# A GNN layer and a mixture of experts: statistics one tile ahead, loads in order of need, one spread for the top score, gathers behind the flag alone

**Profile.** One profiled execution on the slowest core, in us unless ns is written; L12 is line 12 of the kernel. 1 busy time (PEld: TensorE's weight loads), 2 busy tenths in 40 slices (PEclk: granted clock), 3 DMA queues, 4 the chain that ended last, 5 costly groups with the idle time before them and its releaser, 6 DMA issues.

```text
span 644.1 us, 9921 instructions
## 1 busy us (share of the span) xinstructions
PE 564.9 (88%) x3125; PEld 421.6 (65%) x3125; DVE 380.1 (59%) x819; ACT 226.5 (35%) x588; POOL 282.7 (44%) x371
## 2 busy tenths in 40 slices
PE   0883799999999999977884999999999999999780
PEld 0872455555555555557774988888888888888430
DVE  3787789699889899979966122222222222222297
ACT  1463344844333333305532333333333333333100
POOL 2303777777776777229434233333333333331100
PEclk9995699999999999997965999999999999999955
DMA  8864988999988899422256399999999999994198
GB/s 246 302 267 144 311 310 313 351 396 315 312 310 290 305 312 310 168 88 117 98 184 206 99 312 342 344 321 319 337 320 333 307 340 333 316 328 164 43 360 355
DMA packets 58968, 175.97 MB, mean 273 GB/s; under 512 B 10303, under 2 KB 27095, under 8 KB 58419
## 3 DMA queue, kind: packets, MB, share of 16 engines
q1 hardware_dynamic: 38995, 95.90, 42.4%
q0 software_dynamic: 17680, 79.05, 34.4%
q10 hardware_dynamic: 2256, 0.56, 0.5%
HBM read 160.84 MB, written 24.45 MB: 288 GB/s over the span
## 4 chain that ended last, share of the span: by engine, by line
PE 72%; DVE 13%; issue 5%; DMA 4%; POOL 2%; ACT 2%; ACTq 1%; DVEq 0%; POOLq 0%; SPq 0%
PE bank L1490 28%; PE bank L1671 14%; PE bank L1638 13%; PE bank L1645 9%; PE duo L1417 4%; DMA ring<-edge_rows,si 2%; DVE xs L1181 2%; POOL ring L532 2%; DVE ring L950 2%; DVE aggw L929 1%; PE bank L1592 1%; DVE bns L653 1%; DVE ring L796 1%; DVE xs L1069 1%; DVE aggw L673 1%
## 5 line engine op out<-in xcount | busy, mean ns | idle before, releaser
L1490 PE MATMUL bank<-ring,ohr 128*128 128x390 f32 x628 | 210.7, 497 | 4.1 <-DVE ring L796 3.9
L532 POOL DMA_INDIRECT ring<-edge_rows,si x157 | 157.2, 1001 | 80.1 <-PE bank L1490 34.7
L1490 PEld LDWEIGHTS bank<-ring,ohr 128*128 128x128 f32 x628 | 119.8, 192 | 90.3 <-issue 7.6
L796 DVE TENSOR_TENSOR ring<-ring,duo 128x780 f32<-128x780 f32 x157 | 147.7, 964 | 1.2 <-ACT duo L1258 1.2
L595 POOL DMA_INDIRECT y<-ring,so x32 | 32.6, 1017 | 157.7 <-DVE ring L1090 150.2
L1083 DVE TENSOR_SCALAR ring<-bank,bT 128x128 f32<-128x128 f32 x64 | 22.2, 351 | 109.4 <-PE bank L1645 107.0
L1417 PE MATMUL duo<-ident,ring 128*128 128x128 f32 x312 | 48.8, 298 | 18.8 <-DVE ring L950 9.2
L1090 DVE TENSOR_SCALAR ring<-bank,slot_v 128x384 f32<-128x384 f32 x32 | 19.8, 618 | 74.9 <-PE bank L1671 74.9
L1417 PEld LDWEIGHTS duo<-ident,ring 128*128 128x128 f32 x312 | 39.4, 155 | 22.0 <-DVE ring L950 11.3
L1247 ACT ACTIVATE ohr<-iota_p,ndm 128x128 f32<-128x128 f16 x157 | 49.7, 387 | 6.7 <-DVE flags L761 6.7
L1638 PE MATMUL bank<-ring,aggw 128*128 128x128 f32 x384 | 46.4, 278 | 0.0
(11 more groups left out here) (221 smaller groups left out, 752.2 us busy)
## 6 DMA issues: line engine op xcount, KB each, us to landing
aggw<-in_L_ffn_W SPq DMA_DIRECT2D x16, 768.0 KB, 4.6
aggw<-in_L_ffn_Wl SPq DMA_DIRECT2D x16, 768.0 KB, 9.7
aggw<-in_L_ffn_W SPq DMA_DIRECT2D x32, 256.0 KB, 6.0
ring<-y SPq DMA_DIRECT2D x9, 768.0 KB, 6.4
ring<-in_L_ffn_W SPq DMA_DIRECT2D x8, 768.0 KB, 4.8
ring<-in_L_ffn_Wl SPq DMA_DIRECT2D x8, 768.0 KB, 10.0
hres<-in_L_ffn_W SPq DMA_DIRECT2D x8, 768.0 KB, 4.8
hres<-in_L_ffn_Wl SPq DMA_DIRECT2D x8, 768.0 KB, 10.3
```

What stands on the lines that cost most here:

```text
L532: g.indirect_dma_start(ring[:, j % SLOTS * FX:(j % SLOTS + 1) * FX], None, h_dram, bass.IndirectOffsetOnAxis(si[:, j:j + 1], 0), bounds_ch ...
L796: v.tensor_tensor(G[:, k, :, 1:DX], G[:, k, :, 1:DX], w.unsqueeze(2).broadcast_to([P, H, D1]), ALU.mult).then_inc(mult_done, 1)
L1490: ins = T.matmul(pair(g, i), ohr[:, j % SLOTS, :], G[:, j % SLOTS, i * HH:(i + 1) * HH, 1:DX], start=(j == GROUPS[g]), stop=(j == GROUPS[g ...
```

**Old kernel.**

- median of 3 runs: 647.42 us (647.40 to 647.75)
- profiled execution: 645.89 us, span 644.1 us
- granted TensorE clock, mean: 0.932 of full speed
- PE / DVE / ACT / POOL busy: 88% / 59% / 35% / 44% of the span
- first normalised tile ready: 12.6 us
- first gather: 57.12 us

**Computes.**

```python
x = x + gnn(layernorm(x), W_fc, attn_l, attn_r, W_res, src, dst)   # x: 1250 x 768, 20000 edges, sorted by dst
x = x + ffn(layernorm(x)[None], gate_w, W1, b1, W2, b2, W3, b3, Wl, bl)[0]   # 32 experts, top 2

def gnn(h, ...):                       # 12 heads of 64
    hh = h.reshape(n, 12, 64)
    ft = einsum('nhd,ed->nhe', hh, W_fc)
    a1, a2 = einsum('nhd,hd->nh', ft, attn_l), einsum('nhd,hd->nh', ft, attn_r)
    e = leaky_relu(a1[src] + a2[dst], 0.2)
    ee = exp(e - segment_max(e, dst)[dst])
    alpha = ee / segment_sum(ee, dst)[dst]
    agg = segment_sum(alpha[:, :, None] * ft[src], dst)
    res = einsum('nhd,ed->nhe', hh, W_res)
    return relu((res + agg).reshape(n, 768))
```

**Patch.** SyncE now issues the second tile of x and `attn_r` ahead of the edges, and nine weight and bias loads move from ScalarE's queue to SyncE's, behind the edges' columns. ScalarE runs a square root on a constant ahead of its loads, and an exponential on zeros after the last row copy. VectorE makes a tile's statistics (`stats`) one tile before it normalises it (`norm1`), with the small tiles doubled. Copies of the gate, biases and `bd1` go to ScalarE. The range of the targets is turned and tested two tiles before the stage's end; the range of the scores comes from two matmuls against a broadcast column and two reductions, in place of four transposes, four reductions and a spread. `compare(2)` and `compare(3)` move behind the flag, into the edge stage; the first eight sums use four banks in place of two. The gathers no longer wait for `a2s`.

```diff
         SPRE = 8
+        assert SPRE == 8 and AB[SPRE - 1][1] <= OC[2][0]
...
 
             return range(SPRE + b, SPRE + b + 1) if b < SBATCH else ()
+
+        def sum_bank(k):
+
+            return banks[(0, 1, 4, 5)[k % 4] if k < SPRE else k % 2]
 
         def groups_by(b):
...
+        def load_attn(eng, k, w):
+
+            with nc.allow_non_contiguous_dma(reason="attention vectors as columns"):
+                for b in range(2):
+                    eng.dma_start(at[D * b:D * b + D, :, k, b], w.rearrange("(c b) e -> b e c", b=2)[b])\
+                        .then_inc(gnnw_in, 16)
...
             load_x(0)
+            load_x(1)
+            sp.wait_ge(gnnw_zeroed, 2)
+            load_attn(sp, 1, attn_r)
             sp.wait_ge(edges_zeroed, 2)
             for k, a in enumerate((src, dst)):
...
-            for t in range(1, NT):
+            for t in range(2, NT):
                 load_x(t)
...
+            for b in range(2):
+                sp.dma_start(bdn[D * b:D * b + D, 1, D * b:D * b + D], W_res).then_inc(small_in, 16)
+            sp.dma_start(gate_n[:, :], gate_w).then_inc(small_in, 16)
+            for k, w in enumerate((b1, b2, b3)):
+                sp.dma_start(bn[:, k, :], w).then_inc(small_in, 16)
+            for r in range(3):
+                sp.dma_start(bln[r * NX:(r + 1) * NX, :], bl).then_inc(small_in, 16)
             sp.wait_ge(dm_out, 32)
             for k, (lo, hi) in enumerate(OC):
...
+            g.memset(eps[:, :], LN_EPS).then_inc(eps_ready, 1)
             g.memset(at[:, :, :, :], 0.0).then_inc(gnnw_zeroed, 1)
...
             pool.wait_ge(flag2_ready, 1)
             with pool.If(pool.value_load(flags[0:1, 1:2]) < 1):
                 pool.wait_ge(si_ready, 1)
-                pool.wait_ge(a2s_ready, 1)
                 pool.wait_ge(h_out, 16 * NT)
                 for j in range(NE):
...
-            def norm(t, xin, hout, var_ready, sd_ready, done):
+            def stats(t):
+                dve.wait_ge(x_in[t], 16 if t < NT - 1 else 32)
                 for i in range(2):
-                    link(v.bn_stats(bns[:, i, :], xin[:, i * F // 2:(i + 1) * F // 2]))
-
-                dve.wait_ge(done, t)
-                link(v.bn_aggr(mv[:, :], bns[:, :, :]))
-                v.tensor_scalar(ve[:, :], mv[:, 1:2], LN_EPS, None, ALU.add).then_inc(var_ready, 1)
-                dve.wait_ge(sd_ready, t + 1)
-                link(v.reciprocal(rstd[:, :], sd[:, :]))
-                v.tensor_scalar(hout, xin if len(hout.shape) == 2 else xin.rearrange("p (q c) -> p q c", c=C6),
-                                mv[:, 0:1], rstd[:, 0:1], ALU.subtract, ALU.mult).then_inc(done, 1)
+                    link(v.bn_stats(bns[:, i, :], base[:, t, i * F // 2:(i + 1) * F // 2]))
+                if t >= 2:
+
+                    dve.wait_ge(h_ready, t - 1)
+                link(v.bn_aggr(mv[:, t % 2, :], bns[:, :, :]))
+                v.tensor_scalar(ve[:, t % 2:t % 2 + 1], mv[:, t % 2, 1:2], LN_EPS, None, ALU.add).then_inc(var1_ready, 1)
 
             def norm1(t):
-                dve.wait_ge(x_in[t], 16 if t < NT - 1 else 32)
+                dve.wait_ge(sd1_ready, t + 1)
+                link(v.reciprocal(rstd[:, t % 2:t % 2 + 1], sd[:, t % 2:t % 2 + 1]))
                 if t >= 2:
 
                     dve.wait_ge(h_turned, t - 1)
-                norm(t, base[:, t], ht[t % 2], var1_ready, sd1_ready, h_ready)
+                v.tensor_scalar(ht[t % 2], base[:, t], mv[:, t % 2, 0:1], rstd[:, t % 2:t % 2 + 1], ALU.subtract, ALU.mult)\
+                    .then_inc(h_ready, 1)
...
+            stats(0)
+            stats(1)
             norm1(0)
...
+            stats(2)
             norm1(1)
+
+            dve.wait_ge(bd_turned, 1)
+            v.tensor_copy(bd0[:, :, :], banks[4][:, 0:P].rearrange("p (b e) -> p b e", b=2)).then_inc(bd_ready, 1)
+            dve.wait_ge(bd_ready, 1)
+            v.tensor_copy(bdx[:, :, 0:2 * D1].rearrange("p c (b e) -> p c b e", b=2)[:, :, :, 1:D1],
+                          bd0[:, :, :].unsqueeze(1).broadcast_to([P, C6, 2, D])).then_inc(bda_ready, 1)
+            dve.wait_ge(bda_done, 1)
+            bda = banks[5][:, 0:4 * C6].rearrange("p (c k b) -> p c k b", c=C6, k=2)
+            v.tensor_copy(bdx[:, :, 0:2 * D1:D1], bda[:, :, 0, :]).then_inc(bda_ready, 1)
+            v.tensor_copy(bdx[:, :, 2 * D1:2 * DX], bda[:, :, 1, :]).then_inc(bda_ready, 1)
+
             dve.wait_ge(edges_turned, 1)
             link(v.tensor_copy(sd_t[:, :, :], banks[0][:, 0:2 * ETP].rearrange("p (k t) -> p k t", k=2)))
             dve.sem_inc(first_taken, 1)
             v.tensor_copy(si[:, :], sd_t[:, 0, :]).then_inc(si_ready, 1)
-
-            dve.wait_ge(bd_turned, 1)
-            v.tensor_copy(bd0[:, :, :], banks[0][:, 0:P].rearrange("p (b e) -> p b e", b=2)).then_inc(bd_ready, 1)
-            v.tensor_copy(bd1[:, :], banks[0][:, P:2 * P]).then_inc(bd_ready, 1)
-            dve.wait_ge(bd_ready, 2)
-            v.tensor_copy(bdx[:, :, 0:2 * D1].rearrange("p c (b e) -> p c b e", b=2)[:, :, :, 1:D1],
-                          bd0[:, :, :].unsqueeze(1).broadcast_to([P, C6, 2, D])).then_inc(bda_ready, 1)
-            dve.wait_ge(bda_done, 1)
-            bda = banks[2][:, 0:4 * C6].rearrange("p (c k b) -> p c k b", c=C6, k=2)
-            v.tensor_copy(bdx[:, :, 0:2 * D1:D1], bda[:, :, 0, :]).then_inc(bda_ready, 1)
-            v.tensor_copy(bdx[:, :, 2 * D1:2 * DX], bda[:, :, 1, :]).then_inc(bda_ready, 1)
-
+            stats(3)
+            norm1(2)
 
             dve.wait_ge(first_spread, 1)
...
+            stats(4)
+            norm1(3)
 
...
-            for t in range(3, NT):
+            for t in range(4, NT):
+                if t + 1 < NT:
+                    stats(t + 1)
                 norm1(t)
-                if t == NT - 2:
-                    dve.wait_ge(const_ready, 1)
-                    compare(0)
-
-            compare(1)
-            dve.wait_ge(dd_ready, NG)
-            v.tensor_reduce(red[:, 2:3], dd[:, :], AX.X, ALU.max).then_inc(red_ready, 1)
-            v.tensor_reduce(red[:, 3:4], dd[:, :], AX.X, ALU.min).then_inc(red_ready, 1)
+                if t == 6:
+                    dve.wait_ge(dd_ready, NG)
+                    v.tensor_reduce(red[:, 2:3], dd[:, :], AX.X, ALU.max).then_inc(red_ready, 1)
+                    v.tensor_reduce(red[:, 3:4], dd[:, :], AX.X, ALU.min).then_inc(red_ready, 1)
+
+            dve.wait_ge(const_ready, 1)
+            compare(0)
...
-            compare(2)
-
-            dve.wait_ge(small_turned, 1)
-            v.tensor_copy(gateT[:, :, :], banks[1][:, 0:C6 * NX].rearrange("p (c n) -> p c n", c=C6))\
-                .then_inc(smallT_ready, 1)
-            v.tensor_copy(bT[:, :, :, :].rearrange("p k c n -> p (k c n)"),
-                          banks[1][:, C6 * NX:C6 * NX + 3 * HC * NX]).then_inc(smallT_ready, 1)
-            compare(3)
+            dve.wait_ge(red_turned, 1)
+            for i, op in enumerate((ALU.max, ALU.min)):
+                ins = v.tensor_reduce(r4[0:1, i:i + 1], banks[0][0:1, i * P:(i + 1) * P], AX.X, op)
+            link(ins)
+            v.tensor_scalar(over[0:1, 0:1], r4[0:1, 0:1], P - 0.5, None, ALU.is_gt)
+            link(v.tensor_scalar(over[0:1, 1:2], r4[0:1, 1:2], -0.5, None, ALU.is_lt))
+            link(v.tensor_tensor(over[0:1, 2:3], over[0:1, 0:1], over[0:1, 1:2], ALU.max))
+            compare(1)
 
             dve.wait_ge(ft_ready, 4 * NT)
             v.tensor_reduce(red[:, 0:1], ftx[:, :, :, 0], AX.XY, ALU.max).then_inc(red_ready, 1)
...
-            dve.wait_ge(red_turned, 1)
-            for i, op in enumerate((ALU.max, ALU.min, ALU.max, ALU.min)):
-                ins = v.tensor_reduce(r4[0:1, i:i + 1], banks[0][0:1, i * P:(i + 1) * P], AX.X, op)
-            link(ins)
-            dve.sem_inc(top_ready, 1)
-            v.tensor_tensor(over[0:1, 0:1], r4[0:1, 0:1], r4[0:1, 1:2], ALU.subtract)
-            v.tensor_copy(over[0:1, 1:2], r4[0:1, 2:3])
-            link(v.tensor_scalar(over[0:1, 2:3], r4[0:1, 3:4], -1.0, None, ALU.mult))
-            link(v.tensor_tensor(over[0:1, :], over[0:1, :], limit[0:1, :], ALU.is_gt))
-            link(v.tensor_reduce(over1[0:1, :], over[0:1, :], AX.X, ALU.max))
-            v.tensor_copy(flags[0:1, 1:2], over1[0:1, :]).then_inc(flag2_ready, 1)
             dve.wait_ge(top_spread, 1)
-            link(v.tensor_copy(a_top[:, :], banks[1][:, 0:1]))
+            v.tensor_reduce(a_top[:, :], duo[:, 0, 0:P], AX.X, ALU.max)
+            link(v.tensor_reduce(r4[0:1, 2:3], duo[0:1, 0, P:2 * P], AX.X, ALU.min))
+            link(v.tensor_tensor(r4[0:1, 3:4], a_top[0:1, :], r4[0:1, 2:3], ALU.subtract))
+            v.tensor_scalar(flags[0:1, 1:2], r4[0:1, 3:4], MAX_RANGE, over[0:1, 2:3], ALU.is_gt, ALU.max)\
+                .then_inc(flag2_ready, 1)
             link(v.tensor_scalar(m_all[:, :, :], a2, a_top[:, 0:1], None, ALU.add))
...
                     sums(k)
+                compare(2)
                 for k in range(3):
...
```

(165 more changed lines are left out.)

**Effect.** The edit saved 1.2% of the run time.

The changed kernel takes 638.43 us (median of 4 runs, 637.85 to 639.87) against 647.41 us before (median of 4, 646.90 to 647.75); the ratio is 0.9881, with a 95% interval of 0.9862 to 0.9899. The profiled execution took 639.87 us, with a span of 638.1 us and a mean granted clock of 0.923.

What follows compares the result with a forecast made beforehand. VectorE's serial work ahead of the edge loop was taken to gate the first gather. Flag and gather 12.5 us earlier, near 44.6 us, less about 1 us for a compare, leaves 11.5 us: 635.9 us, range 632.3 to 640.0 us.

Steps and rivals of the forecast that it cites:

- The start: Ahead of the tile loop: table load first and two tiles of statistics ahead ready the first normalised tile about 4.5 us sooner.
- The tile loop: VectorE's normalising of tiles: statistics one tile ahead hide a 0.27 us square-root wait per tile, about 2 us over the stage.
- the weight copies: Ahead of the edge loop: the weight copies stop waiting for slower loads, perhaps 1 us.
- The flag: Ahead of the first gather's flag: two compares moved out, bias copies to ScalarE, fewer row reductions; together about 5 us.
- The stores of the edge rows should just keep up: Edge-row stores ahead of the first gather: claimed to keep pace with the earlier flag; nothing taken off for them.
- its way to a slower time: Stores queue behind broadcast loads, gathers start no earlier than 57.12 us, compares add 2.9 us: 650.3 us; slower chance 0.03.
- A compare in the third batch: Edge loop: the compare put into the third batch, where VectorE has little idle time, gives back about 1 us.
- The edge loop's first batches wait for gathers: Start of the edge loop: batches wait for gathers (4.51 us in the chain), so most of the 12.5 us reaches the end.
- the saved table load: Start of the edge loop: the 1.28 us table load is gone from there, but the gathers cover it.

**Why the prediction held, and where its sum was off.**

The time, 638.43 us, lies in the range of 632.3 to 640.0 us and on the side that was forecast, but the gain is 9.0 us and not 11.5 us. The main cause of the gain: VectorE reaches the flag 12.05 us sooner, and the first gather, which stands behind the flag, is issued at 47.47 us in place of 57.12 us. From there on the edge stage runs at the pace of the gathers, one every 1.30 us, so a microsecond won ahead of the first gather is won at the last one, less what delays gathers on the way. The shares of the flag, by undoing parts on the chip: with all small loads ahead of the first square root again, the flag came 5.0 us later; with the statistics no longer one tile ahead, 3.2 us later; with both undone, 8.2 us later. The remaining 3.9 us (55.52 against 51.64 us) are the rest of the change, which was not split further.

- *The start: about 4.5 us.* Right: the first normalised tile was ready at 7.75 us instead of 12.59 us, as the table load now stands at 0.78 us and not at 10.18 us, behind fifteen loads. With the loads first again the tile was ready at 12.68 us.
- *The tile loop: about 2 us from a wait of 0.27 us per tile, and 1 us from the weight copies.* Right mechanism, undersized: a tile follows the next 2.28 us later, and 2.64 us with the head start undone, so 0.36 us per tile; undoing it moved the flag by 3.2 us. The wait of 1.28 us that VectorE had ahead of the weight copies is gone from the trace too; what that alone was worth was not tried.
- *The flag: about 5 us, in all 12.5 us.* The sum was 12.05 us, but that it came so close is in part luck. The two head starts brought 8.2 us, where 6.5 us were forecast; all the rest, weight copies and flag, brought 3.9 us, where 6 us were forecast. The trace shows one place where the flag's term went: VectorE no longer sets the pace at the end of the first stretch, but waits there 0.78 us for TensorE and 1.38 us for ScalarE's last row copy. Two compares of 2.9 us, put back ahead of the flag, moved it by only 2.2 us.
- *The stores of the edge rows should just keep up.* This is the step that failed: the stores were put at no cost. The first gather waited for the last row store, which took 5.72 us from its issue to landing, behind 5 MB of broadcast loads and nine other stores in the same queue. The change starts the stores 4.8 us sooner but the loads ahead of them only 0.6 us sooner, and the stores' median landing rose from 4.4 to 11.5 us. With two of the four broadcast loads issued behind the stores, the median landing fell from 11.5 to 5.6 us, the last store landed in 2.7 us, and the first gather came at 45.55 us, 1.89 us behind the flag. In the changed kernel it is 4.00 us behind it, so the stores cost 2.1 us. The Trainium skill, page "DMA: Bandwidth & Descriptors", section "Queues, rings and completion order", says that each DMA engine consumes a queue's descriptors in ring order; the landing times with and without the loads in front fit that, though order was not tried apart from the load on the DMA engines. The prediction had this queue, and compares that lengthen the edge loop by 2.9 us, as its way to a slower time: both came true in part, at 2.1 and 2.0 us, and took back only a third of what was won at the flag.
- *A compare in the third batch gives back about 1 us, as VectorE has little idle time there.* The cost was 2.0 us, for both compares and by another way: each held up the gather beside it (1.80 and 2.20 us instead of 1.00). From the first gather to the last, it takes 207.54 us with the compares in the edge stage and 205.60 us with them put back ahead of the flag; it was 205.53 us before the change. With them put back the kernel took 636.49 us, 0.9830 of the kernel before on the same chip, against 0.9881 for the change as it stands.
- *The edge loop's first batches wait for gathers, so most reaches the end, and the saved table load does not.* Right: the first weighing came 11.59 us earlier (68.54 to 56.95 us), in part because the table load, which ended at 68.28 us before, no longer stands ahead of it. The second batch came 7.85 us earlier, the last gather 7.64 us. But the forecast sum took nothing off for what does not reach the end, other than the 1 us for the compare.

So 12.05 us at the flag, less 2.1 us for the stores and 0.3 us more between flag and gather (1.60 us before the change, 1.89 us now; not looked into), leave 9.65 us at the first gather; less 2.0 us for the compares, 7.64 us at the last. The median says 9.0 us. The stretch behind the last gather scatters by 3.8 us between executions (379.3 to 383.1 us), so the difference of 1.4 us is not put down to the change, and it is luck that the median lies nearer the forecast than the last gather does. In the first 120 us of that stretch the mean granted TensorE clock was 0.83 of full speed in the changed kernel's execution, 0.86 in that of before and 0.84 to 0.87 in the other five. But the execution at 0.84 took 380.4 us for the stretch, less than the 381.5 us of before, so the clock alone does not settle the scatter.

Two parts of the change show no gain of their own in the traces. Moving two compares behind the flag won next to nothing at the first gather: with them put back the flag came at 45.68 us, and by the 1.89 us from flag to gather that would give 47.57 us (an estimate), against the 47.47 us to which the store held the changed kernel. In that run the store landed late, at 48.27 us, behind loads that were issued 1.9 us later for a reason that stays open; even so the last gather was 0.24 us earlier, not later. The two remedies, the loads behind the stores and the compares ahead of the flag, were not tried together. That the gathers no longer wait for the split scores cannot have counted, as these were ready at 43.98 us and the store landed at 46.58 us in the changed kernel; this was read from the trace, not tried alone.

**What to carry to other kernels.**

When a change brings a stage's gate forward, list every other wait at that gate and ask when each of them would end: the stores behind the gate shared a queue with loads that nobody needed yet, and issuing these later was worth 1.9 us at the first gather. Work moved behind a gate costs what it does to the engine that sets the pace there, not to the engine that runs it: here two compares on VectorE lengthened two gathers on GpSimd. Where several head starts meet the same slack, the first one undone looks cheap; undo them together before crediting each.

**What was not expected of the hardware.**

A gather on GpSimd and a compare on VectorE (bf16, one SBUF input, 1.45 or 1.54 us) do not overlap freely. In five executions with ten such compares, a gather that was within 0.2 us of its end when the compare began took its 1.00 us (six cases), and each of the ten gathers that still ran after that ended behind the compare. Where that gather had begun 0.14 or 0.25 us ahead of the compare, it ended 0.12 us behind it (two cases, 54.75 against 54.63 us). Where it began during the compare it ended 0.86 to 0.88 us behind it (eight cases, 80.74 against 79.88 us), nearly a whole gather of 1.00 us later. Gathers beside VectorE's multiplications of two inputs (0.96 us, fp32) stayed at 1.00 us. The Trainium skill, page "SBUF — State Buffer", section "SBUF: two separate sides", says that a VectorE operation in a 2-port mode locks GpSimd out of a shared port pair, so that GpSimd cannot write DMA descriptors until the operation ends. The traces fit that, as a gather that ran on beside a compare ended only behind it; in which mode the compares ran, no trace here shows. The same page of the Trainium skill, section "A bandwidth-pool intuition that's wrong", puts the end of the blocking about 115 ns behind the end of the VectorE operation: next to the 0.12 us of the gathers that had begun first, but not the 0.87 us of those that began during the compare.
